# Attention in one core: the last 13 keys as a job of their own, three score places of one bank, weighing two items back

## The diff under test

- The scores of the last 13 keys leave the step. A new job kind "K", one a group, computes them for the whole group into `spare`; DVE copies them to TL and takes their minimum. ACT takes the exponential of a whole group's tail at once, after DVE has subtracted the row minima.
- A step's scores now fill one bank, and there are three places; PE computes scores of step n+3. The queries carry a negative scale, so a minimum stands for the maximum; DVE finds it with a tensor_scalar that also writes P, over 512 columns.
- In PE's item the weighing stands last and is that of the item two back. The two `keep_busy` matmuls a step are gone. O has two banks.
- In ACT's item exp(n+1) stands ahead of the split of item n and of the read of its job.
- The last part of the key and query splits, the scaling of the norm and the split of the values move from DVE to POOL. The stack is loaded part by part. The first batch is taken out of the loop.
- Jobs stand at other steps; the buffers and semaphores follow.

```diff
-    P = sb("P", [128, 3, T], F32)
-    TL = sb("TL", [128, 2, NH2, TAIL], F32)
+    P = sb("P", [128, 3, KT], F32)
+    TL = sb("TL", [128, 4, NH2, TAIL], F32)
+    least_tail = sb("least_tail", [128, 4, NH2], F32)
+    least = sb("least", [128, 4, NH2], F32)
...
+    S = pb("S", [128, 3 * 512], F32)
+    TB = pb("TB", [128, 2 * 512], F32)
     spare = pb("spare", [128, 512], F32)
+    O = pb("O", [128, 2 * 512], F32)
 
 
     scored = Count(sem("scored"), STEPS, STEPS)
...
-    tailed = Count(sem("tailed"), STEPS, 3)
+    tail_shifted = Count(sem("tail_shifted"), NG)
+    tail_exped = Count(sem("tail_exped"), NG)
     turned = Count(sem("turned"), ITEMS, 24)
     hi_ready = Count(sem("hi_ready"), ITEMS)
     lo_ready = Count(sem("lo_ready"), ITEMS, 2)
     weighed = Count(sem("weighed"), ITEMS, 2)
-    o_read = Count(sem("o_read"), NG, 1)
+    o_read = Count(sem("o_read"), NG, 2)
...
-    V_JOBS = [("V", j) for j in range(3)]
-    D_JOBS = [("D", i) for i in range(NQ + 1)]
-
...
-        return S[:, 512 * (k % 6):512 * (k % 6 + 1)]
...
+
+    def pe_tail_scores(pe, b, gi, PJ):
+
+        kind, a, i = GROUPS[gi]
+        t0 = 128 * i
+        if gi == 0:
+            pe.wait_ge(stack_in[0].sem, stack_in[0].at(b, 16 * 18 - 1))
+        if gi == NQ:
+            pe.wait_ge(zt_in.sem, zt_in.at(b, 16 * PACK - 1))
+            pe.wait_ge(tail_stack.sem, tail_stack.at(b, PACK - 1))
+        if kind == "T":
+            for x, h in enumerate(range(PACK * a, PACK * (a + 1))):
+                nc.tensor.matmul(PJ[:, 0:TAIL], QZ[:, h, :], QKS[:, KLO, h, KT:T], start=(x == 0), stop=False)
+            return nc.tensor.matmul(PJ[:, 0:TAIL], ident[:, :], Z[:, band_tile(gi), REL:REL + TAIL],
+                                    start=False, stop=True)
+        if i == NQ - 1:
+            band_loaded(pe, b, gi)
+        for h6 in range(NH2):
+            h, out = a * NH2 + h6, PJ[:, h6 * TAIL:(h6 + 1) * TAIL]
+            if i == NQ - 1:
+                nc.tensor.matmul(out, QKS[:, Q, h, t0:t0 + 128], QKS[:, KLO, h, KT:T], start=True, stop=False)
+                last = nc.tensor.matmul(out, ident[:, :], Z[:, band_tile(gi) + h6, 128 + REL:128 + REL + TAIL],
+                                        start=False, stop=True)
...
+                last = nc.tensor.matmul(out, QKS[:, Q, h, t0:t0 + 128], QKS[:, KHI, h, KT:T], start=True, stop=True)
+        return last
+
     def pe_score(pe, b, n):
 
         gi, h6, k = STEP[n]
         kind, a, i = GROUPS[gi]
-        base = slot(n)
-        if n == 0 or n == LAST[NQ - 1][0] + 1:
+        t0, out = 128 * i, S[:, slot(n):slot(n) + KT]
+        if n == 0 or n == FIRST[NQ]:
             s = stack_in[0 if n == 0 else 1]
             pe.wait_ge(s.sem, s.at(b, 16 * 18 - 1))
-        pe.wait_ge(exped.sem, exped.at(b, n - 2 if n >= 2 else n - 1 - n * 1))
+        pe.wait_ge(exped.sem, exped.at(b, n - 3))
         if kind == "M":
-            zb = BAND.index(gi)
             if h6 == 0:
-                z = z_in[zb % 2]
-                pe.wait_ge(z.sem, z.at(b, 16 * (zb // 2) + 15))
-            h, t0 = a * NH2 + h6, 128 * i
-            tile = (zb % 2) * NH2 + h6
-            w0, w1 = max(0, t0 - REL), min(T, t0 + 128 + REL)
...
-            w0, w1 = t0 - REL, T
-            heads = [(h, QZ[:, h, :]) for h in range(PACK * a, PACK * (a + 1))]
-        for lo, hi in ((0, min(w1, KT)), (KT, w1)):
-            if lo < hi:
-                for x, (h, q) in enumerate(heads):
-                    nc.tensor.matmul(S[:, base + lo:base + hi], q, QKS[:, KLO, h, lo:hi], start=(x == 0), stop=False)
-                z0 = max(lo, w0)
-                last = nc.tensor.matmul(S[:, base + z0:base + hi], ident[:, :],
-                                        Z[:, tile, z0 - t0 + REL:hi - t0 + REL], start=False, stop=True)
-        for lo, hi in ((w1, KT), (KT, T)):
-            if lo >= w1 and lo < hi:
-                h, q = heads[0]
-                last = nc.tensor.matmul(S[:, base + lo:base + hi], q, QKS[:, KHI, h, lo:hi], start=True, stop=True)
+            heads, tile = [(h, QZ[:, h, :]) for h in range(PACK * a, PACK * (a + 1))], band_tile(gi)
...
-
-        for _ in range(times):
-            nc.tensor.matmul(turned_bank(k, 128, KT).rearrange("p (j t) -> p j t", t=128), idle[:, :], idle[:, :].unsqueeze(1).broadcast_to([128, NK, 128]), start=True, stop=True)
 
     def pe_turn(pe, b, k):
 
         gi, h6, n = ITEM[k]
         pe.wait_ge(lo_ready.sem, lo_ready.at(b, k - 2))
-        if h6 is not None:
-            keep_busy(pe, k, 2)
         if h6 is None:
-            pe.wait_ge(tailed.sem, tailed.at(b, n))
+            pe.wait_ge(tail_exped.sem, tail_exped.at(b, gi))
             last = nc.tensor.transpose(turned_bank(k, TROWS, 128),
...
-    def split_d(dve, b, s):
-        dve.wait_ge(split3.sem, split3.at(b, s))
-        nc.vector.tensor_tensor(part(s, 2), whole(REST[s]), part(s, 1), ALU.subtract).then_inc(split4.sem, 1)
+    def split_d(pool, b, s):
+        pool.wait_ge(split3.sem, split3.at(b, s))
+        settle(pool)
+        nc.gpsimd.tensor_tensor(part(s, 2), whole(REST[s]), part(s, 1), ALU.subtract).then_inc(split4.sem, 1)
...
+        gi, h6, k = STEP[n]
         act.wait_ge(maxed.sem, maxed.at(b, n))
-        act.wait_ge(tailed.sem, tailed.at(b, n - 3))
-        k = STEP[n - 3][2] if n >= 3 else STEP[STEPS + n - 3][2] - ITEMS
-        act.wait_ge(turned.sem, turned.at(b, k))
-        nc.scalar.activation(P[:, n % 3, :], S[:, slot(n):slot(n) + T], ACT.Exp, bias=nmax[:, n % 3:n % 3 + 1])\
-          .then_inc(exped.sem, 1)
+        act.wait_ge(turned.sem, turned.at(b, step_item(n - 3)))
+        x = h6 if GROUPS[gi][0] == "M" else 0
+        nc.scalar.activation(P[:, n % 3, :], S[:, slot(n):slot(n) + KT], ACT.Exp,
+                             bias=least[:, gi % 4, x:x + 1], scale=-1.0).then_inc(exped.sem, 1)
+
+    def act_tail_exp(act, b, gi):
+
+        act.wait_ge(tail_shifted.sem, tail_shifted.at(b, gi))
+        t = TL[:, gi % 4, :, :].rearrange("p h t -> p (h t)")
+        nc.scalar.activation(t, t, ACT.Exp).then_inc(tail_exped.sem, 1)
...
     def dve_max(dve, b, n):
 
+        gi, h6, k = STEP[n]
+        x = h6 if GROUPS[gi][0] == "M" else 0
+        if n == FIRST[gi]:
+            dve.wait_ge(job_free, key_no(b, gi) + 1)
         dve.wait_ge(scored.sem, scored.at(b, n))
-        nc.vector.tensor_reduce(nmax[:, n % 3:n % 3 + 1], S[:, slot(n):slot(n) + T], AX.X, ALU.max, negate=True)\
-          .then_inc(maxed.sem, 1)
-
-    def keep_tail(dve, b, n):
-
-        gi, h6, k = STEP[n]
-        if h6 == 0:
-            before = LAST[gi - 2][1] if gi >= 2 else LAST[NG - 1 if gi == 0 else NG - 2][1] - ITEMS
-            dve.wait_ge(turned.sem, turned.at(b, before))
-        dve.wait_ge(exped.sem, exped.at(b, n))
-        src = P[:, n % 3, KT:T]
-        if GROUPS[gi][0] == "M":
-            ins = nc.vector.tensor_copy(TL[:, gi % 2, h6, :], src)
-        else:
-            ins = nc.vector.tensor_copy(TL[:, gi % 2, :, :], src.unsqueeze(1).broadcast_to([128, NH2, TAIL]))
-        ins.then_inc(tailed.sem, 1)
+        dve.wait_ge(turned.sem, turned.at(b, step_item(n - 3)))
+        nc.vector.tensor_scalar(P[:, n % 3, :], S[:, slot(n):slot(n) + KT], least_tail[:, gi % 4, x:x + 1], 3.0e38,
+                                ALU.min, ALU.min, accum_out=least[:, gi % 4, x:x + 1]).then_inc(maxed.sem, 1)
+
+    def shift_tail(dve, b, gi):
+
+        dve.wait_ge(maxed.sem, maxed.at(b, LAST[gi][0]))
+        t = TL[:, gi % 4, :, :]
+        m = least[:, gi % 4, :] if GROUPS[gi][0] == "M" else least[:, gi % 4, 0:1].broadcast_to([128, NH2])
+        nc.vector.tensor_tensor(t, bcast(m, TAIL), t, ALU.subtract).then_inc(tail_shifted.sem, 1)
...
@@ -1062,14 +1133,16 @@
             for c in range(2):
                 sp.wait_ge(stack_in[c].sem, b * 16 * 18)
         sp.wait_ge(split4.sem, split4.at(b, s))
-        sp.dma_start(parts_dram[s].rearrange("k c p t -> p k c t"), XP[:, s, :, :, :]).then_inc(parts_out.sem, 16)
-
-    def load_stack(sp, b, c):
-
-        for s in range(3):
-            for g, k in enumerate(COPIES[0 if s == Q else 1]):
-                sp.dma_start(QKS[g * HD:(g + 1) * HD, s, c * NH2:(c + 1) * NH2, :],
-                             parts_dram[s, k, c].rearrange("(h d) t -> d h t", d=HD)).then_inc(stack_in[c].sem, 16)
+        sp.dma_start(parts_dram[s].rearrange("k c p t -> p k c t"), XP[:, s, :, :, :]).then_inc(parts_out[s].sem, 16)
+
+    def load_stack(sp, b, c, s):
+
+        if c == 0:
+            sp.wait_ge(parts_out[s].sem, parts_out[s].at(b, 15))
+            settle(sp)
+        for g, k in enumerate(COPIES[0 if s == Q else 1]):
+            sp.dma_start(QKS[g * HD:(g + 1) * HD, s, c * NH2:(c + 1) * NH2, :],
+                         parts_dram[s, k, c].rearrange("(h d) t -> d h t", d=HD)).then_inc(stack_in[c].sem, 16)
 
     def store_results(sp, b):
...
                 if more:
+                    sp.wait_ge(scored.sem, scored.at(b, TSTEP))
+                    settle(sp)
```

(211 more changed lines are left out.)

257 lines of the change are left out of this document (134 added, 123 removed), and 7 rows, old and new, of the table AT_STEP.

## The program it belongs to

```python
q, k, v = split(layernorm(h) @ qkv_w.T + qkv_b)        # 12 heads, head_dim 16, T = 525
attn_scores = jnp.einsum('bhtd,bhsd->bhts', q, k)
rel_pos = jnp.clip(rng[None, :] - rng[:, None], -16, 16) + 16
rel_scores = jnp.einsum('bhtd,tsd->bhts', q, rel_pos_emb[rel_pos])
attn = jax.nn.softmax((attn_scores + rel_scores) * head_dim ** -0.5, axis=-1)
out = jnp.einsum('bhts,bhsd->bhtd', attn, v)
h = h + (out.reshape(B, T, 192) @ out_w.T + out_b)
```

## The kernel as it stood

| | |
|---|---|
| median time of three runs | 2951.28 us |
| time of the profiled execution, its span | 2969.52 us, 2967.3 us |
| PE busy, share of the span | 2226.4 us, 75% |
| DVE busy | 2062.5 us, 70% |
| ACT busy | 1510.0 us, 51% |
| POOL (GpSimd) busy | 422.9 us, 14% |
| granted PE clock, mean of the span | 0.874 |
| attention | from about 330 to 1850 us of the span |

### Profiler output for the unedited kernel

One profiled execution on the slowest core, in us unless ns is written; L12 is line 12 of the kernel. 1 busy time (PEld: TensorE's weight loads), 2 busy tenths in 40 slices (PEclk: granted clock), 3 DMA queues, 4 the chain that ended last, 5 costly groups with the idle time before them and its releaser, 6 DMA issues. The chain is left out here.

```text
span 2967.3 us, 48701 instructions
## 1 busy us (share of the span) xinstructions
PE 2226.4 (75%) x17656; PEld 1590.0 (54%) x17656; DVE 2062.5 (70%) x3179; ACT 1510.0 (51%) x2149; POOL 422.9 (14%) x742
## 2 busy tenths in 40 slices
PE   0223476776776778777687785999999999999997
PEld 0122355655555556555565662566666656665665
DVE  5993355645556445564455655699899999999997
ACT  4232244443444433434335446566776777677664
POOL 1324111211212112121122210000000000000000
PEclk9555688888888878979789896999999999999998
DMA  4443715316245152441623502000000000000000
GB/s 122 127 137 94 119 47 104 97 31 116 57 84 109 40 116 57 83 106 30 124 63 70 120 21 114 1 5 13 8 12 4 12 8 12 4 12 8 1 9 13
DMA packets 198408, 171.18 MB, mean 58 GB/s; under 512 B 23093, under 2 KB 194054, under 8 KB 197014
## 3 DMA queue, kind: packets, MB, share of 16 engines
q1 hardware_dynamic: 192097, 163.74, 23.8%
q0 software_dynamic: 4608, 4.66, 0.6%
q10 hardware_dynamic: 1525, 0.31, 0.1%
HBM read 98.26 MB, written 70.36 MB: 57 GB/s over the span
## 5 line engine op out<-in xcount | busy, mean ns | idle before, releaser
L1608 PE MATMUL L<-W2S,E 128*128 128x384 f16 x2112 | 541.4, 334 | 54.9 <-DVE E L1693 39.3
L942 DVE TENSOR_REDUCE nmax<-S 128x1 f32<-128x525 f32 x408 | 286.4, 702 | 388.3 <-PE S L697 303.8
L1610 PE MATMUL L<-W2S,E 128*128 128x192 f16 x2112 | 527.0, 250 | 0.0
L1693 DVE TENSOR_TENSOR E<-E,SP 128x3072 f16<-128x3072 f16 x242 | 434.2, 1798 | 0.0
L912 ACT ACTIVATE PTH<-S 128x512 f16<-128x512 f32 (+1 forms) x496 | 261.8, 536 | 337.5 <-PE S L718 165.8
L919 DVE SCALAR_TENSOR_TENSOR PTL<-S,PTH 128x512 f16<-128x512 f32 (+1 forms) x496 | 295.7, 611 | 157.5 <-ACT PTH L912 153.8
L703 PE MATMUL S<-idle 128*128 128x512 bf16 x816 | 270.5, 416 | 137.9 <-DVE PTL L919 104.0
L718 PE MATMUL S<-ident,P 128*128 128x128 f32 x1632 | 281.8, 300 | 107.2 <-ACT P L900 82.2
L900 ACT ACTIVATE P<-S,nmax 128x525 f32<-128x525 f32 x408 | 282.3, 694 | 154.8 <-DVE nmax L942 153.5
L1587 PE MATMUL L<-E,W1S 128*128 128x384 f16 x1056 | 346.6, 328 | 13.3 <-DVE E L1693 11.7
L1588 PE MATMUL L<-E,W1S 128*128 128x384 f16 x1056 | 346.5, 328 | 0.0
(11 more groups left out here) (246 smaller groups left out, 4013.6 us busy)
## 6 DMA issues: line engine op xcount, KB each, us to landing
skew_dram<-U SPq DMA_DIRECT2D x64, 480.0 KB, 4.7
Z<-skew_dram SPq DMA_DIRECT2D x64, 480.0 KB, 4.2
QKS<-parts_dram SPq DMA_DIRECT2D x288, 98.4 KB, 5.4
parts_dram<-XP SPq DMA_DIRECT2D x24, 590.6 KB, 4.5
ST<-in_L_ffn_w_dram SPq DMA_DIRECT2D x4, 1536.0 KB, 19.4
ST<-in_L_ffn_w_dram SPq DMA_DIRECT2D x2, 3072.0 KB, 17.0
w_dram<-W2S SPq DMA_DIRECT2D x2, 3072.0 KB, 13.9
W2S<-w_dram SPq DMA_DIRECT2D x2, 3072.0 KB, 13.4
```

What stands on the lines that cost most here:

```text
L942: nc.vector.tensor_reduce(nmax[:, n % 3:n % 3 + 1], S[:, slot(n):slot(n) + T], AX.X, ALU.max, negate=True)\
L1608: nc.tensor.matmul(L2[:, o:o + 2 * D], E[:, m % 2, 0, k, t], w, start=(m == 0 and k == 0), stop=False)
L1610: last = nc.tensor.matmul(L2[:, o + D:o + 2 * D], E[:, m % 2, 1, k, t], W2S[:, :, m * CP + k, 0, :], start=False, stop=last_k)
L1693: nc.vector.tensor_tensor(out, at, by, ALU.mult).then_inc(basis_ready, 1)
```

## Timing with the edit

Faster: a run takes 10.5% less time than it did.

The changed kernel took 2650.97 us (median of four runs, 2642.93 to 2652.96), the kernel before on the same chip 2959.86 us: a ratio of 0.8955, 95% interval 0.8908 to 0.9003. That is 309 us less, or 39 us for each of the eight batches.

What follows compares the result with a forecast made beforehand. Engines' waits on each other, 3.6 us a step, were taken to bound attention. Gains of 25 + 10 + 5 + 2 less 3 made 39 us a batch, 312 in all: 2951 to 2639, stated as 2645 us, range 2520 to 2800.

Steps and rivals of the forecast that it cites:

- The steps with jobs: Attention steps carrying a job, about 25 of 51: 1.0 us saved at each, 25 us a batch.
- the wait of 1.73 us: ACT's wait for PE's job ahead of the read at 1010.87; 1.0 us of it was counted as saved.
- The boundary of the batches: Between two batches of attention: most waiting stays, 2 us a batch gained by earlier loading of stack parts.
- ACT's idle stretch of 11 us: At the batch boundary ACT stood for 11.18 us; the forecast said this stays.
- the wait for the stacked keys: At the batch boundary: much of it stays, as last parts go through POOL while others load earlier; 2 us gained.
- The quiet steps: Attention steps outside the 25 with jobs: 0.4 us less each, 10 us a batch.
- The removed work: Two dummy matmuls a step on PE and small DVE tail copies gone: 5 us a batch added.
- The strongest way to the other side: PE in attention: without dummies the clock stays at half speed, about 2985 us; slower by over 1% had chance 0.05.
- collisions with transfers: Deduction from the summed gains in attention: 3 us a batch.

## Afterwards

### Why the prediction was right in its total, and what its terms measured

The forecast was 2645 us with a range of 2520 to 2800; 2651 us was measured. The way to it was half right.

**The main cause.** ACT took the read of a job ahead of the next exponential, so in every step with a job that ACT reads, the exponential, PE's transposes, scores and job, ACT's read and the next exponential ran one after another. The change puts the exponential of step n+1 ahead of the read of step n. With that one edit made in the kernel before, it took 2779 us in place of 2963, 184 us less (ratio 0.9348); with that edit undone in the changed kernel the time rose by 6.3%, about 165 us. From both sides that is a little over half of the 309 us. The granted clock moved with the order, from 0.84 to 0.90 in the middle of attention with the edit and from 0.89 to 0.77 without it, so part of the effect may pass through the clock. By estimate that part is small: taking the dummies out of the kernel before lowered its clock from 0.84 to 0.75 and cost 0.8%, and putting them into the changed kernel raised its clock from 0.89 to 0.95 and changed nothing.

**The steps with jobs.** The forecast gave them 25 us a batch, from 25 steps of 1.0 us. The traces show 22: 93.0 to 75.0 us for steps 18 to 41 and 19.0 to 15.3 us for steps 3 to 8. The mechanism held, and the product nearly did, but its two factors were off in opposite ways. ACT reads only 19 of the 25 jobs (DVE reads the other six), and the wait of 1.73 us on which the 1.0 was based is one of the shorter ones: in the batch from 891 to 1075 us of the kernel before ACT waited 0.96 to 6.29 us ahead of these 19 reads, 45 us in all, about half of which came back.

**The boundary of the batches: the step that failed.** The forecast held that ACT's idle stretch of 11 us "stays, as does much of the wait for the stacked keys" and counted 2 us. It was 16 us: steps 48 to 50 went from 17.6 to 4.6 us and steps 0 to 2, in which the 11 us lie, from 16.3 to 13.3. So the 11 us did stay for the most part; what failed is the wait for the stack and the band, which did not stay. With the old loading order put back, the changed kernel took 2.5% more, some 67 us, and steps 48 to 50 took 13.9 us. So about 9 of the 16 us are the order of the transfers. In the kernel before, the store of the band's rows stood in one queue behind 18 loads of the stack (9.2 us of issue at one end of a batch), and PE then waited 4.95 us for the band there and up to 8.6 us elsewhere. The diff showed that order, and the timeline of the queue would have shown the wait; the forecast read neither. The other 7 us were not isolated. The traces show two stops of PE for its own instructions at the loop's end before, 5.98 and 3.95 us, and a single stop of 7.9 us after, in which DVE and ACT waited 6.60 and 7.40 us for theirs and PE waited for DVE. A load of ACT's table (1.28 us), which the kernel before repeats in each batch and the changed one does not, is no part of it: at the end of the batch at 1075 us it and the exponential behind it were done some 5 us before PE went on at 1082.14. "Runtime: NRT & Kernel Launch" of the Trainium skill, in Instruction fetch mechanics, says that a taken branch whose target is not at hand forces a DMA fetch before the engine can go on. The traces agree in this much: packets of 16 KB of a DMA queue of the kind `instruction` fall inside these stops, at 1078.9 and 1084.8 us before and at 754.6 us after. Such packets also come elsewhere, and the changed kernel's DMA engines were busy for 0.98 of the time around its stop (745 to 760 us); that the engines waited for just these packets was not tried.

**The quiet steps.** Forecast 10 us a batch; the traces show 4 (26.4 to 24.0 and 15.7 to 14.0). Three score places and weighing two items back were to give this. With scores only two steps ahead the changed kernel was no slower (ratio 0.8876 against 0.8955), so the third place gives nothing. And with weighing last in PE's item ACT's split waited 132.0 us in 500 for the weighing two items back, against 42.5 us before, since only two buffers hold its results. What that costs was not tried. The kernel before with the new order of ACT alone needed 71.9 us for steps 18 to 41, the changed one 75.0, but that is no measure of it: one of the six batches took 82.3 us and the others 72.4 to 75.7, and with scores two steps ahead, where the wait was as long (133.6 us), they took 72.7.

**The removed work.** Forecast 5 us a batch for dummies and tail copies; the dummies gave nothing, and DVE got no time back. With the dummies put back the changed kernel took 2654 us against 2651, at a granted clock of 0.95 in place of 0.89 in the middle of attention. In the kernel before their removal made it 0.8% slower, and the clock there fell from 0.84 to 0.75. "TensorE: Matmul & The Clock Gate" of the Trainium skill, in Part 1, says that the throttled state is the default and activity releases it, which these four clocks agree with. On DVE the small copies went, but the new pass is longer: 740 ns and 80 ns more for the read of its accumulator, against 702 ns for the maximum. With all the tail's work, DVE spent 0.99 us a step on maximum and tail after, 0.95 us before (171.4 us in 173 steps, 126.3 us in 133 steps, 500 to 1000 us of each trace). The tail's move out of the step was not tried alone, so what it gave or cost beyond DVE's time is open.

**The strongest way to the other side** was that the clock would fall without the dummies. Its mechanism is real: in the kernel before without them PE was busy 341 of 500 us at a clock of 0.75, against 362 us at 0.84 with them. After the change PE has fewer long stops; without any dummy it was busy 385 us, and its clock was 0.89.

That the sum came out right is luck: 14 us too little at the boundary stood against 14 us too much in the other terms (3, 6 and 5). The 3 us that the forecast took off for collisions with transfers happen to match what the first and the last batch have less, 42 us in the middle batches against 39 in the mean of eight; no run isolates a collision.

### What to carry to other kernels

An in-order engine that serves a main loop and side jobs should take what the main loop needs next ahead of what it must wait for: here one such swap was worth some 6% by itself, while taking the dummies out and running the scores a third step ahead were worth nothing. The same holds for a DMA queue: the transfer that the next stage waits for goes ahead of the long row of loads (2.5% here). Before one counts freed engine time as a gain, see whether that engine had idle time around it; and when a batch ends in a stall, read the queue's timeline there before writing "stays".

### What the runs showed of the hardware

GpSimd held DVE up. The changed kernel moved one subtraction of each split to GpSimd. DVE's timeline, and GpSimd's, in the changed kernel:

```profile
567.02 1.24 DVE L950 TENSOR_TENSOR kl<-kl,XP 96x1050 f32<-96x1050 f32 x1
571.80 2.47 DVE L950 TENSOR_TENSOR kf<-kf,XP 96x1050 f32<-96x1050 f32 x1 [0.42 <-ACT XP L945]
```

```profile
570.98 2.18 POOL L959 TENSOR_TENSOR XP<-kl,XP 96x1050 bf16<-96x1050 f32 x1 [4.33 <-ACT XP L954]
```

A DVE operation of the same kind and shape took 1.24 us alone and 2.47 us when GpSimd's had begun before it. It ended 1.1 us after GpSimd's end (574.27 against 573.16), about its own length. In the kernel before, where DVE does that subtraction itself, the second operation (`kf`) took 1.24 us in the median of eight batches; in the changed kernel it took 2.47 us. "SBUF — State Buffer" of the Trainium skill, in SBUF: two separate sides, says that a DVE operation with two SBUF inputs and a GpSimd one that reads SBUF exclude each other for a whole instruction; the trace agrees. It cost 1.2 us of DVE once a batch. The DVE split behind it had its input at 572.8 us and started at 574.19; what that cost the kernel was not measured.
